# New durations in the list scheduler that orders a four-block attention kernel

### Which function is being tuned?

```python
# block 0 (16 heads of 8; k and v are the tokens' and the context's, concatenated)
x = x + softmax(where(causal_or_context, q @ k.T * scale, -inf)) @ v
x = x + gelu(ln(ln(x)) @ w1 + b1) @ w2 + b2
# block 1
x = attention(ln(x), ln(x)) @ Wo1 + bo1 + x
x = attention(ln(x), context) @ Wo2 + bo2 + x
x = geglu(ln(x)) @ Wff2 + bff2 + x
# block 2: two single-head attentions, each + residual and two norms, then two gelu layers and a norm
# block 3
x = softmax(x @ Wq @ (context @ Wk).T * scale) @ (context @ Wv) + x
```

### Which lines change?

The durations in `plan` are replaced; the jobs, their dependencies and the code that each engine runs for a job are the same. The diff is cut: every transpose entry `mm(P, 2.5, False)` becomes `mm(P, 1.05)`, shown here once.

```diff
-SEM_HOP = 0.1
+SEM_HOP = 0.07
+PE_LATENCY = 0.15
 DMA_TIME = 2.8
...
     def mm(n, count=1, fp32=True):
-        return ("PE", count * (0.02 + n / (800 if fp32 else 2200)))
+        return ("PE", count * (0.005 + n / (592 if fp32 else 2390)))
 
     def act(n, count=1, columns=0):
 
-        return ("ACT", count * (0.06 + 0.095 * columns + n / 1215))
+        return ("ACT", count * (0.14 + 0.095 * columns + n / 1215))
 
     def dve(n, count=1):
-        return ("DVE", count * (0.065 + n / 960))
+        return ("DVE", count * (0.1 + n / 960))
...
-        add(("stats", k, hf), None, [dve(P, 2), dve(10, 2), ("DVE", SEM_HOP), ("POOL", 0.81 + SEM_HOP)], [src])
+        add(("stats", k, hf), None, [dve(P, 2), dve(10, 2), ("DVE", 0.3), ("POOL", 0.71 + SEM_HOP)], [src])
...
-        add(("mid", *key), None, [dve_sb(n, 2), ("DVE", SEM_HOP), ("SP", 0.3)], [key], DMA_TIME)
-        add(("stk", *key), None, [("SP", 0.2)],
+        add(("mid", *key), None, [dve_sb(n, 2), ("DVE", SEM_HOP), ("SP", 1.5)], [key], 2.2)
+        add(("stk", *key), None, [("SP", 0.9)],
             [("mid", *key), ("qzero", HALVES * key[1] + key[2]) if key[0] == "q" else
-             ("ones", *key)], DMA_TIME)
+             ("ones", *key)], 3.2)
...
-        add(("turn", 0, hf), "R" if hf else "ACC", [mm(P, 2.5, False), act(HT)], [n, ("col",)])
+        add(("turn", 0, hf), "R" if hf else "ACC", [mm(P, 1.05), act(HT)], [n, ("col",)])
...
-        add(("hid", hf), "AB", [mm(HT, 4), ("ACT", 1.3), act(HT, 4, 1), ("ACT", 1.3)], [("turn", 2, hf)])
+        add(("hid", hf), "AB", [mm(HT, 4), act(HT, 4, 1)], [("turn", 2, hf)])
...
-            add(key, "R", [mm(n * 1.05, 1, False), dve(n)], need)
+            add(key, "R", [mm(n + P * (a == CAUSAL and u[2] != "ctx"), 1, False), dve(n)], need)
...
-        add(("nm", c), "R", ([dve(8)] if joined(c) else []) + [("POOL", 0.57 + 2 * SEM_HOP), ("PE", 0.5), act(2 * HT, 2)], units)
+        add(("nm", c), "R", ([dve(8)] if joined(c) else []) + [("POOL", 0.67 + 2 * SEM_HOP), ("PE", 0.17), act(2 * HT, 2)], units)
...
-            add(("ST", c, kt), "AB", [mm(n + P / 2 * diagonal(c, kt), 4, False), act(columns)], [("nm", c), before,
+            add(("ST", c, kt), "AB", [mm(n + P * diagonal(c, kt), 1 if kt == "B" else 4, False), act(columns)], [("nm", c), before,
...
-            add(("PV", c, kt), "ACC" if i == 0 else None, [mm(n, 4, False)],
+            add(("PV", c, kt), "ACC" if i == 0 else None, [("PE", 0.01 + n / 592)],
...
-        now = clock[e] + SEM_HOP
+        now = clock[e] + SEM_HOP + (PE_LATENCY if e == "PE" else 0.0)
```

More of the change, by code:

```diff
@@ L235, in plan @@
         add(("v", CAUSAL, hf), "R", [mm(P, 2), dve(HT)], [("turn", 0, hf), ("load", "bc0"), ("v_ones",)])
-    add(("ctxT",), "R", [mm(P, 2.5, False), act(S)], [("load", "ctx")])
+    add(("ctxT",), "R", [mm(P, 1.05), act(S)], [("load", "ctx")])
     split(("kc", 0), S, [("ctxT",), ("load", "w1"), ("col",)])
@@ L247, in plan @@
         add(("bias", "b2", hf), None, [pool(HT)], [("hat", 2, hf)])
-        add(("turn", 2, hf), "R", [mm(P, 2.5, False), act(HT)], [("hat", 2, hf)])
-        add(("hid", hf), "AB", [mm(HT, 4), ("ACT", 1.3), act(HT, 4, 1), ("ACT", 1.3)], [("turn", 2, hf)])
+        add(("turn", 2, hf), "R", [mm(P, 1.05), act(HT)], [("hat", 2, hf)])
+        add(("hid", hf), "AB", [mm(HT, 4), act(HT, 4, 1)], [("turn", 2, hf)])
         add(("ffn", 0, hf), "R", [mm(D, 8), dve(HT)], [("hid", hf), ("bias", "b2", hf)])
@@ L252, in plan @@
         norm(3, hf, ("ffn", 0, hf), False)
-        add(("turn", 3, hf), "R", [mm(P, 2.5, False), act(HT)], [("hat", 3, hf)])
+        add(("turn", 3, hf), "R", [mm(P, 1.05), act(HT)], [("hat", 3, hf)])
         split(("k", SELF, hf), HT, [("turn", 3, hf)])
@@ L258, in plan @@
         outs = [("out", GROUPS * (HALVES + hf) + g) for g in range(GROUPS)]
-        add(("turn", 11, hf), "R", [mm(P, 2.5, False), act(HT)], outs)
+        add(("turn", 11, hf), "R", [mm(P, 1.05), act(HT)], outs)
         add(("wo", SELF, hf), "R", [mm(D, 2), dve(HT)], [("turn", 11, hf), ("bias", "bo1", hf)])
@@ L262, in plan @@
         norm(4, hf, ("wo", SELF, hf), False)
-        add(("turn", 4, hf), "R", [mm(P, 2.5, False), act(HT)], [("hat", 4, hf)])
+        add(("turn", 4, hf), "R", [mm(P, 1.05), act(HT)], [("hat", 4, hf)])
         split(("q", CROSS, hf), HT, [("turn", 4, hf)])
         outs = [("out", GROUPS * (2 * HALVES + hf) + g) for g in range(GROUPS)]
-        add(("turn", 12, hf), "R", [mm(P, 2.5, False), act(HT)], outs)
+        add(("turn", 12, hf), "R", [mm(P, 1.05), act(HT)], outs)
         add(("wo", CROSS, hf), "R", [mm(D, 2), dve(HT)], [("turn", 12, hf), ("bias", "bo2", hf)])
@@ L270, in plan @@
         norm(5, hf, ("wo", CROSS, hf), False)
-        add(("turn", 5, hf), "R", [mm(P, 2.5, False), act(HT)], [("hat", 5, hf)])
+        add(("turn", 5, hf), "R", [mm(P, 1.05), act(HT)], [("hat", 5, hf)])
         add(("lin", hf), "AB", [mm(HT, 4), act(HT, 4, 1)], [("turn", 5, hf)])
@@ L274, in plan @@
         add(("ffn", 1, hf), "R", [mm(D, 8), dve(HT)], [("gate", hf), ("bias", "bff2", hf)])
-        add(("turn", 7, hf), "R", [mm(P, 2.5, False), act(HT)], [("ffn", 1, hf)])
+        add(("turn", 7, hf), "R", [mm(P, 1.05), act(HT)], [("ffn", 1, hf)])
         add(("kd", hf), "R", [mm(HT), act(HT)], [("turn", 7, hf)])
@@ L283, in plan @@
     add(("qd", "m"), "R", [mm(HT), act(HT)], both7)
-    add(("own",), "R", [mm(P, 2.5, False), dve(HT)], both7 + [("kd", 1), ("qd", "m")])
+    add(("own",), "R", [mm(P, 1.05), dve(HT)], both7 + [("kd", 1), ("qd", "m")])
     add(("bias", "m", 0), None, [pool(HT)], [("own",)])
@@ L303, in plan @@
             add(("bias", "c", 0), None, [pool(HT)], [("hat", k + 1, 0)])
-        add(("turn", turn, 0), "R", [mm(P, 2.5, False), act(HT)], [("hat", k + 1, 0)])
+        add(("turn", turn, 0), "R", [mm(P, 1.05), act(HT)], [("hat", k + 1, 0)])
         last = ("turn", turn, 0)
@@ L309, in plan @@
             norm(10, 0, ("h2",), True)
-            add(("turn", 10, 0), "R", [mm(P, 2.5, False), act(HT)], [("hat", 10, 0)])
+            add(("turn", 10, 0), "R", [mm(P, 1.05), act(HT)], [("hat", 10, 0)])
             last = ("turn", 10, 0)
@@ L350, in plan @@
         add(("acc", c), None, [act(HT)], [pv, ("out", c - 2) if c >= 2 else None])
-        add(("out", c), "R", [mm(P, 2.5, False), ("DVE", 0.25 + SEM_HOP)], [("acc", c)])
+        add(("out", c), "R", [mm(P, 1.05), ("DVE", 0.25 + SEM_HOP)], [("acc", c)])
     followers = {j: [] for j in jobs}
```

### What does the profiler show before the change?

The page is one execution under the profiler, slowest core; times in us unless marked ns, Lnnn a source line. Parts: engine busy times, 40 slices in busy tenths (PEclk is TensorE's granted clock), DMA queues, the critical chain, the costliest instruction groups (busy, mean ns, idle before and its releaser), DMA issues.

```text
span 308.2 us, 6143 instructions; the slowest of 8 cores (305.4 to 308.2 us)
## 1 busy us (share of the span) xinstructions
PE 247.3 (80%) x2178; PEld 140.1 (45%) x2178; DVE 174.9 (57%) x492; ACT 168.8 (55%) x289; POOL 51.7 (17%) x123
## 2 busy tenths in 40 slices
PE   0778998998997827777999999977889877859575
PEld 0556664454444524553543344533434565625232
DVE  6486675866772481658666667356273465262431
ACT  5635774466669616025867776846678553402232
POOL 8203413300030120101000002013011110020100
PEclk9999999999999875769999999997899999996879
DMA  6920052000001234000210000201200000000000
GB/s 165 311 100 2 2 155 54 2 2 2 0 3 33 31 102 103 2 0 0 79 29 0 2 2 0 86 18 40 66 2 2 1 2 0 0 0 2 0 0 17
DMA packets 14242, 10.91 MB, mean 35 GB/s; under 512 B 2381, under 2 KB 13831, under 8 KB 14087
## 3 DMA queue, kind: packets, MB, share of 16 engines
q1 hardware_dynamic: 13591, 9.99, 11.6%
q10 hardware_dynamic: 624, 0.54, 0.7%
HBM read 7.41 MB, written 3.12 MB: 34 GB/s over the span
## 4 chain that ended last, share of the span: by engine, by line
PE 48%; DVE 20%; ACT 13%; issue 11%; DMA 4%; POOL 2%; ACTq 1%; POOLq 0%; SPq 0%; DVEq 0%
PE psum L852 8%; DVE mx L1348 8%; PE psum L822 8%; PE psum L784 5%; PE psum L882 3%; PE psum L752 3%; ACT q_stack L1149 3%; DMA q_stack<-q_scratch 3%; ACT E L1161 2%; PE psum L848 2%; PE psum L776 2%; PE psum L996 2%; ACT acc_s L1169 2%; DVE st L1295 2%; DMA q_scratch<-parts 2%
## 5 line engine op out<-in xcount | busy, mean ns | idle before, releaser
L1348 DVE TENSOR_REDUCE mx<-psum 128x2 f32<-128x308 f32 (+5 forms) x176 | 93.4, 583 | 45.0 <-PE psum L780 12.0
L1161 ACT ACTIVATE E<-psum 128x1024 f32<-128x1024 f32 (+1 forms) x72 | 70.1, 976 | 38.4 <-PE psum L822 26.4
L822 PE MATMUL psum<-q_stack,k_stack 114*128 114x256 bf16 (+1 forms) x224 | 35.1, 266 | 3.4 <-ACT E L1161 1.9
L852 PE MATMUL psum<-E,v_self 128*9 128x256 f32 (+1 forms) x448 | 32.9, 366 | 0.6 <-ACT acc_s L1169 0.4
L784 PE MATMUL psum<-k_stack,q_stack 114*128 114x512 bf16 (+3 forms) x96 | 28.7, 326 | 5.4 <-DVE mx L1348 2.3
L1149 ACT COPY q_stack<-psum 2x512 bf16<-2x512 bf16 x48 | 27.5, 572 | 9.4 <-PE psum L801 8.4
L1599 POOL TENSOR_SCALAR nm<-mx 128x8 bf16<-128x8 f32 x24 | 5.8, 240 | 139.6 <-DVE mx L1348 87.5
L822 PEld LDWEIGHTS psum<-q_stack,k_stack 114*128 114x128 bf16 x224 | 19.8, 97 | 17.3 <-issue 7.0
L1587 POOL TENSOR_TENSOR rs<-ve,nhalf 128x2 f32<-128x2 f32 x17 | 12.2, 718 | 43.7 <-DVE ve L1302 43.7
L784 PEld LDWEIGHTS psum<-k_stack,q_stack 114*128 114x128 bf16 x96 | 9.0, 97 | 20.0 <-issue 14.2
L780 PE MATMUL psum<-k_stack,q_stack 114*128 114x256 bf16 x64 | 11.9, 297 | 4.6 <-DVE mx L1348 2.9
(11 more groups left out here) (183 smaller groups left out, 430.3 us busy)
## 6 DMA issues: line engine op xcount, KB each, us to landing
q_stack<-q_scratch SPq DMA_DIRECT2D x10, 192.0 KB, 3.4
wset<-in_weights SPq DMA_DIRECT2D x1, 1664.0 KB, 15.9
bc<-in_bc SPq DMA_DIRECT2D x1, 960.0 KB, 11.2
q_scratch<-parts SPq DMA_DIRECT2D x5, 192.0 KB, 2.3
wset<-in_weights SPq DMA_DIRECT2D x1, 832.0 KB, 9.2
k_stack<-k_scratch SPq DMA_DIRECT2D x4, 192.0 KB, 4.0
q_scratch<-parts SPq DMA_DIRECT2D x5, 128.0 KB, 2.0
k_scratch<-parts SPq DMA_DIRECT2D x2, 192.0 KB, 2.6
```

The lines of the kernel that those rows point to most:

```text
L822: mm = pe.matmul(ps[:, j * HT:j * HT + HT - q0], k, q, start=True, stop=not masked)
L852: mm = pe.matmul(o, v, e[:, j, 0:HT - q0], start=first, stop=last, tile_position=(0, KB * j), skip_group_check=True)
L1161: r = act.activation(e[:, :, 0:m], ps.rearrange("p (j t) -> p j t", j=4)[:, :, 0:m], ACT.Exp)
L1348: dve.tensor_reduce(o, src, AX.X, ALU.max).then_inc(frees(job), 1)
```

### How fast was the old version?

| | us |
|---|---|
| median of three runs | 310.67 (310.2 to 311.63) |
| the profiled execution | 310.09 |
| span of its slowest core | 308.2 |
| PE busy (share of the span) | 247.3 (80%) |
| DVE busy | 174.9 (57%) |
| ACT busy | 168.8 (55%) |
| POOL busy | 51.7 (17%) |

### Did it help?

Run time went up by 1.3%.

The changed kernel took 314.86 us (median of four runs, 314.31 to 315.54) against 311.04 us for the kernel before beside it: a ratio of 1.0133, 95% interval 1.0102 to 1.0164. It is slower by 3.8 us. The span of the slowest core in the profiled execution went from 308.2 to 312.4 us.

What follows compares the result with a forecast made beforehand. Time was to move only where wrong order idles an engine, with ScalarE limiting attention steps. About 4 of TensorE's 27.2 us idling return, 1.5 us go to bank collisions, the rest changes little: 308.2 us, range 303 to 314.

Steps and rivals of the forecast that it cites:

- the start and the serial tail after 245 us "change little": The kernel's start and its part after 245 us, nearly 100 us together, were forecast to change little.
- the term for the banks: About 1.5 us were forecast to be lost to new collisions of the rotating PSUM banks.
- About 4 us of idling come back, mostly from 75 to 215 us: Of TensorE's 27.2 us of idling between 75 and 245 us, an estimated 4 us return through the new order.
- The higher rank of the trip through DRAM: The trip's planned duration goes from about 6.2 to 7.9 us, so its chain is ranked higher.
- The trip near 114 us: Last queries' DRAM trip at the first-to-second attention hand-over, 114.41 to 121.62 us: 7.2 us on the chain whatever the order.
- The rival named, table loads that the plan no longer sees: ScalarE exponentials queue behind unplanned 1.3 us loads, two per half; 2.6 us lost in one half, ending at 314 us; 0.32 slower.
- Truer durations: New planned durations mostly nearer to measured ones; they show ScalarE limiting an attention step, 1.02 us against TensorE's 0.99.

### Why was the prediction wrong?

The prediction was 308.2 us (303 to 314), faster; the kernel took 314.86 us, slower.

- **The main cause is the order late in the kernel.** From the first round of the second half in the third attention to the start of the single-head blocks, the slowest core took 33.8 us instead of 29.5; over the eight cores it was 31.2 to 34.6 us, where each took 29.5 before. With the old order put back from the third attention on, and the new one kept before it, this was 29.5 us again on all cores and the kernel took 311.40 us, 0.9990 times the kernel before (0.9962 to 1.0018).
- **The step that failed** is the sentence that the start and the serial tail after 245 us "change little", with only 1.5 us set against the gain elsewhere, for collisions of banks. The forecast looked for gains where TensorE idles and took for granted that order elsewhere can't do harm. No run measures the term for the banks. What the runs show in its place is 4.3 us on the slowest core, in two parts. First, 1.7 us on every core, at 236 to 245 us on the slowest: the new order gives TensorE a group of the first half's feed-forward matmuls (1.89 us at 241.21 us) ahead of the last steps of the last attention round, and the second half is what the end waits for. With the old order put back only for the jobs behind the attention rounds, this part was gone on all cores. Second, 2.7 us on the slowest core, and 0 to 3.2 us over the eight, between the last round and the single-head blocks: there TensorE's clock fell to half for some 3 to 10 us on seven cores, and on the one where it held the stretch took 22.1 us, as before. Why the clock falls there in the new order and not in the old isn't shown. Another 1.3 us went between the second attention and the second half's first round in the third, and 1.5 us came back behind the start of the single-head blocks.
- **The start did not change little either.** The first row maximum came at 20.2 us on every core before and at 20.5 to 24.1 us after, 24.1 on the slowest.
- **"About 4 us of idling come back, mostly from 75 to 215 us" was nearly right, and no gain of the metric.** From the first row maximum to the end of the second attention the slowest core took 180.2 us instead of 184.0, and the mean of eight 180.1 instead of 182.9. But the later start took it: on the mean core 1.1 us was left, and the slowest passed the end of the second attention at 204.3 us against 204.2. The slowest of eight counts. With the late order put back, the mean span of the cores was 306.0 us over all compared runs against 307.2 for the kernel before, but that of the slowest 309.1 against 309.4.
- **The higher rank of the trip through DRAM** would send it earlier, and the first half's trip for the third attention did go out 4.6 us earlier (191.86 against 196.42 us); its four rounds ended 12 us earlier. That bought nothing: the second half's first round there ended at 236.3 us instead of 235.0. The trip near 114 us, which the forecast held to be on the chain whatever the order, was no longer on it.
- **The rival named, table loads that the plan no longer sees**, did not act: both kernels load a table eight times, and the changed one never between 125 and 295 us, where its loss lies. That this rival was priced at 314 us, near the 314.86 measured, is luck.
- **"Truer durations" was right, and is no measure of the order.** The plan's own end, which the program computes when it is built, moved from 278.6 to 293.4 us, nearer to the spans of 308.2 and 312.4 us, while the order became worse.

Five added matmuls that made the start nearly even on all cores left 315.22 us, so the late cores at the start are not the cause. As whole times, the edits don't add up one by one: the old order put back behind the rounds alone gave 315.18 us, ten matmuls added where TensorE waits ahead of the second half's rounds, alone, 311.77 to 319.24 us in five runs (ratio 1.0129, 1.0064 to 1.0193), both together 312.35 us, 1.0027 (0.9994 to 1.0060). One rival stays untested. The rank gives jobs of the first half 4.0 more in both kernels, and no run changes that figure, so whether it is what put the first half's feed-forward ahead under the new durations is open.

### What carries over to other kernels?

A greedy list scheduler fed with better durations gives another order, not surely a better one: it has to be judged stage by stage, by when the last of several parallel chains passes each mark. Work of the chain that is ahead should not stand in front of the chain that ends last, even when it is ready first: here that cost 1.7 us on every core, and finishing four rounds of the first half 12 us early was worth nothing. A mark passed on all eight cores tells order, which costs every core the same, from the clock, which costs each core something else. Where the slowest of eight cores counts, a mean gain of 1 us can vanish in their spread.

### What was not expected of the hardware?

Cores that run the same instructions in one execution differ by when TensorE's clock rises and falls. In the changed kernel the first rise to the full 2.4 GHz came at 13.9 to 16.3 us on five cores and at 21.9 to 23.4 us on three (the same six matmuls took 0.81 us on core 0 and 1.49 us on core 6 there). On those three, TensorE also waited for work behind a load that landed at 13.7 to 14.0 us (by 13.4 us on the five); their first row maximum started about 3 us later. In the run with ten matmuls in the hole, the two cores whose clock did not fall took 29.2 us each from the end of the second attention to the second half's first round in the third, the six whose clock fell to 1.2 GHz 31.4 to 33.4 us.

The Trainium skill, "TensorE: Matmul & The Clock Gate", Part 1, says that the throttled clock is the default and activity releases it. The traces here agree: filling the wait at the start moved the latest rise from 23.4 to 17.0 us.
